# Both heads' scores of a unit in one PSUM bank where they fit, with one mask matmul for both

## What was changed

In units with 128 or 256 keys (qt 0 and 1) the scores of both heads go into the first bank of the pair, side by side; the second head's matmul no longer starts the bank anew, and one mask matmul whose moving operand is the mask read twice (128x2x128) adds to both diagonals. In units with 384 or 512 keys each head keeps its bank, and the two mask matmuls come after both score matmuls. The readers take the new places.

```diff
+            def one_bank(n):
+                return unit(n)[1] < 2
+
+            def scores(n):
+                slot = sc_slot("score", n)
+                return slot[:, 0, :].rearrange("p (e k) -> p e k", e=2) if one_bank(n) else slot
...
                     for e in range(2):
-                        mm(o[:, e, 0:keys], q_sb[:, g % 2, 2 * a + e, qt * P:(qt + 1) * P], k_sb[:, g, 0:keys],
-                           start=True, stop=False)
-                        last = mm(o[:, e, keys - P:keys], identb[:, :], mask[:, :], start=False, stop=True)
+                        mm(scores(n)[:, e, 0:keys], q_sb[:, g % 2, 2 * a + e, qt * P:(qt + 1) * P], k_sb[:, g, 0:keys],
+                           start=e == 0 or not one_bank(n), stop=False)
+                    if one_bank(n):
+                        last = mm(scores(n)[:, :, keys - P:keys], identb[:, :], mask[:, :].unsqueeze(1).broadcast_to([P, 2, P]),
+                                  start=False, stop=True)
+                    else:
+                        for e in range(2):
+                            last = mm(scores(n)[:, e, keys - P:keys], identb[:, :], mask[:, :], start=False, stop=True)
                     last.then_inc(scored.sem, 1)
...
-                        last = nc.scalar.activation(probs[:, n % 2, e, 0:keys], sc_slot("score", n)[:, e, 0:keys], ACT.Exp,
+                        last = nc.scalar.activation(probs[:, n % 2, e, 0:keys], scores(n)[:, e, 0:keys], ACT.Exp,
...
-                    V.tensor_reduce(nmax[:, n % 2, :], sc_slot("score", n)[:, :, 0:keys], AX.X, ALU.max, negate=True)\
+                    V.tensor_reduce(nmax[:, n % 2, :], scores(n)[:, :, 0:keys], AX.X, ALU.max, negate=True)\
```

More of the change, by code:

```diff
@@ L555, in score @@
                     sc_free(pe, i, "score", n)
-                    o, keys = sc_slot("score", n), P * (qt + 1)
+                    keys = P * (qt + 1)
                     if n % UPG == 0:
```

## The program it belongs to

```python
scores = einsum('bgrqd,bgkd->bgrqk', qg, k_states) / sqrt(dqk)
scores = where(causal, -inf, scores)          # causal = triu(ones, k=1)
attn = softmax(scores, axis=-1)
out = einsum('bgrqk,bgkv->bgrqv', attn, v_states)
x = x + out @ w_o
x = x + ssm_branch(ctx, layernorm(x))         # a scan over 512 positions, 16 states
x = x + ffn(layernorm(x))                     # weights rounded to blocks of 4-bit values
```

## Where the time went without the edit

| | before |
|---|---|
| time, median of 3 runs | 1334.79 us (1329.8 to 1340.65) |
| profiled execution: time / span | 1329.63 / 1327.8 us |
| TensorE matmuls busy, share of span | 1045.8 us, 79% |
| VectorE busy | 1006.4 us, 76% |
| ScalarE busy | 746.5 us, 56% |
| GpSimd busy | 472.7 us, 36% |
| score matmuls (L564), as executed | 512, 189.5 us |
| mask matmuls (L566) | 256, 58.6 us |
| row maxima (L1065) | 128, 104.3 us |
| 400 to 430 us, in attention: TensorE / VectorE / ScalarE busy | 27.35 / 29.95 / 25.18 us |

### Its profile

The page is one execution under the profiler, slowest core; times in us unless marked ns, Lnnn a source line. Parts: engine busy times, 40 slices in busy tenths (PEclk is TensorE's granted clock), DMA queues, the critical chain, the costliest instruction groups (busy, mean ns, idle before and its releaser), DMA issues. The chain is left out here.

```text
span 1327.8 us, 16178 instructions
## 1 busy us (share of the span) xinstructions
PE 1045.8 (79%) x5469; PEld 574.1 (43%) x5490; DVE 1006.4 (76%) x1006; ACT 746.5 (56%) x1495; POOL 472.7 (36%) x187
## 2 busy tenths in 40 slices
PE   6469887986889799588878967888942278999997
PEld 3135454533445454344555424555421133444443
DVE  2599898567989866798996679889898699544344
ACT  3478686437768754677776267778302143444442
POOL 0035454302555530165454004555565235101010
PEclk9679998997899899889989997999985589999999
DMA  9025554400855460075545206555700510202020
GB/s 305 1 47 109 106 120 94 113 0 16 191 104 103 96 143 2 8 167 105 114 88 127 76 8 147 116 111 104 195 20 32 192 41 0 96 1 95 0 95 32
DMA packets 35241, 116.86 MB, mean 88 GB/s; under 512 B 6352, under 2 KB 7120, under 8 KB 25952
## 3 DMA queue, kind: packets, MB, share of 16 engines
q0 software_dynamic: 9216, 67.11, 25.4%
q1 hardware_dynamic: 25952, 48.80, 10.9%
HBM read 36.21 MB, written 8.39 MB: 34 GB/s over the span
## 5 line engine op out<-in xcount | busy, mean ns | idle before, releaser
L1317 POOL TENSOR_TENSOR ring<-ring,c_sb 128x2048 f32<-128x2048 f32 x44 | 199.5, 4534 | 288.8 <-DVE ring L1097 262.3
L564 PE MATMUL SC<-k_sb,queries 128*128 128x512 f32 (+3 forms) x512 | 189.5, 481 | 25.5 <-ACT queries L806 15.9
L1097 DVE TENSOR_TENSOR_SCAN ring<-dA,ring 128x2048 f32<-128x2048 f32 x44 | 197.1, 4480 | 2.5 <-ACT dA L842 2.5
L842 ACT ACTIVATE dA<-dt,A 128x511 f32<-128x511 f32 x256 | 170.5, 722 | 5.4 <-DVE dA L1178 5.3
L830 ACT ACTIVATE probs<-SC,nmax 128x128 f32<-128x128 f32 (+3 forms) x256 | 132.6, 527 | 42.9 <-DVE nmax L1065 42.7
L604 PE MATMUL AV<-probsT,v_sb 128*64 128x128 f32 x1280 | 103.1, 292 | 60.9 <-DVE heads_out L1079 60.2
L806 ACT ACTIVATE probsT<-TR 128x512 f32<-128x512 f32 (+1 forms) x192 | 100.9, 528 | 70.1 <-PE TR L579 68.6
L1065 DVE TENSOR_REDUCE nmax<-SC 128x2 f32<-128x256 f32 (+3 forms) x128 | 104.3, 815 | 38.2 <-PE SC L566 38.0
L1521 DVE SCALAR_TENSOR_TENSOR hlo<-hid,hscale,hhi 128x512 f16<-128x512 f32 x64 | 68.6, 1080 | 83.8 <-ACT hhi L1580 83.7
L564 PEld LDWEIGHTS SC<-k_sb,queries 128*128 128x128 f32 x512 | 88.6, 208 | 76.1 <-issue 45.4
L579 PE MATMUL TR<-ident,probs 128*128 128x128 f32 x640 | 110.6, 289 | 10.8 <-DVE xs L1049 6.7
(11 more groups left out here) (195 smaller groups left out, 1915.9 us busy)
## 6 DMA issues: line engine op xcount, KB each, us to landing
y<-ring POOLq DMA_DIRECT2D x44, 1024.0 KB, 7.0
y<-padded POOLq DMA_DIRECT2D x20, 1024.0 KB, 7.3
xn<-in_x SPq DMA_DIRECT2D x5, 1024.0 KB, 5.1
zn<-x_scratch SPq DMA_DIRECT2D x5, 1024.0 KB, 7.7
xs<-in_x SPq DMA_DIRECT2D x4, 1024.0 KB, 10.9
queries<-rot SPq DMA_DIRECT2D x64, 64.0 KB, 2.0
x_scratch<-xs SPq DMA_DIRECT2D x4, 1024.0 KB, 5.0
chunk<-in_w_blocks SPq DMA_DIRECT2D x4, 1024.0 KB, 10.0
```

The source lines that it names most:

```text
L564: mm(o[:, e, 0:keys], q_sb[:, g % 2, 2 * a + e, qt * P:(qt + 1) * P], k_sb[:, g, 0:keys], start=True, stop=False)
L842: last = nc.scalar.activation(dA[s % 2][:, m, 1:S], dt[:, m, 1:S], ACT.Exp, scale=A[:, m, s:s + 1])
L1097: V.tensor_tensor_scan(r, dA[s % 2][:, :, :].rearrange("p m l -> p (m l)"), r, 0.0, ALU.mult, ALU.add)\
L1317: G.tensor_tensor(by_rows(ring[s % 3]), by_rows(ring[s % 3]), c_sb[:, s % 2, :].unsqueeze(1).broadcast_to([P, NI, S]), ALU.mult).then_inc( ...
```

## Timing with the edit

New time over old: 1.0037, so close to no change.

| | before | after |
|---|---|---|
| time, median of 17 runs each | 1330.52 us (1328.45 to 1340.65) | 1336.38 us (1330.08 to 1341.29) |
| profiled execution: time / span | 1329.63 / 1327.8 us | 1334.78 / 1333.0 us |
| mean granted TensorE clock, profiled execution | 0.914 | 0.909 |
| mask matmuls | 256, 58.6 us | 64 of 256 columns, 19.2 us, and 128 of 128 columns, 17.6 us |
| row maxima on VectorE | 128, 104.3 us | 128, 104.0 us |

The ratio of the times is 1.0037, with a 95% interval of 1.0020 to 1.0054: the kernel became slower by about 5 us, by the ratio, and by 5.9 us between the two medians. TensorE has 64 matmuls less to do, and the work of VectorE is the same.

A forecast was written before the change was run, and what follows sets the result against it. In attention TensorE and VectorE were taken as a nearly full ring, VectorE setting most of the pace. About 3 us from 24 waits and perhaps 2 us at attention's end made 4 to 5 us saved: 1330.5 us, range 1322 to 1338 us.

The forecast's parts named there:

- VectorE sets the pace in attention: Attention, 400 to 430 us: TensorE (27.35 us busy) and VectorE (29.95 us) nearly full; VectorE sets most of the pace.
- The saving per unit: Attention's 128 score units: 0.08 to 0.13 us each, by order in long and dropped matmul in short; 10 to 17 us TensorE time.
- the sum of the passes: Unit of 384 keys: two heads' fp32 passes 1.28 us, with 0.06 us per mask matmul, make 1.40 us.
- The gain on the path: Attention: about 3 us in VectorE's 24 waits, perhaps 2 us where TensorE is full at attention's end; 4 to 5 us, 0.3%.
- The 3 us for the 24 waits of VectorE: Attention: VectorE waits for masked scores in 24 of 128 units, 38.0 us in all; the saving shortens these by about 3 us.
- The failed step: Whole kernel: VectorE and ScalarE read as many elements as before, so the gains sum to 4 to 5 us.
- The rival that I named: Attention: both heads' scores finish together, VectorE's scan slips 0.1 us in 128 units, about 1348 us; slower by over 1%: 0.04.

## Review

### Why the prediction was wrong

The kernel became slower by 0.37% where a gain of 0.3% was forecast. 1336.38 us is inside the stated range of 1322 to 1338 us and within 1%, but on the other side. That it lies so near the forecast of 1330.5 us is luck in part: the forecast started from the median of three runs of the kernel before, 1334.79 us, and 17 runs put that kernel at 1330.52 us. A gain of 4 to 5 us would have given about 1326 us.

**The main cause of the outcome is TensorE's clock.** The granted clock fell to half in more of TensorE's waits for VectorE, and TensorE then did the next scores at half speed while VectorE stood waiting for them: 3.0 us lost at a single place. One wait of 2.65 us stands in each of the four batches of both kernels; behind it the clock fell in one batch before and in three after. The mean clock went from 0.9110 to 0.9052, and at equal clock the two kernels take the same time (1334.3 and 1334.4 us at 0.908). With four filler matmuls, whose result nobody reads, put into that wait in each batch, the changed kernel took 1331.45 us at a clock of 0.9103, as fast as the kernel before. The same four in the kernel before changed nothing that could be measured (ratio 0.9997).

Why the clock falls more often is not shown. VectorE sets the pace in attention, so most of TensorE's saved time became idle time: over the scans of batch 1 VectorE's busy time was 141.74 us before and 141.73 us after; 32 units shorter by 0.05 to 0.06 us are 1.6 to 1.9 us, an estimate from the starts of the rows, and only 0.38 us of it shortened the batch.

By the Trainium skill, in "TensorE: Matmul & The Clock Gate", section "What's actually happening", a monitor sets the clock by how busy TensorE has lately been, "the default state is throttled, and activity releases the throttle". The trace agrees: the low stretch from 855 to 860 us (0.50) begins in TensorE's wait of 2.65 us (0.83 from 853 to 854 us), and with filler work in that wait the clock stayed at 1.00. In three batches of the kernel before the clock also stayed at 1.00 through the same wait without filler work.

**That VectorE sets the pace in attention,** and that only a small part of TensorE's saving lies on the path, was right.

**The saving per unit, forecast at 0.08 to 0.13 us,** was too large: 0.06 us in a unit of 384 keys (1.56 to 1.50 us), and 0.05 us in one of 256 keys, from its first score to what follows (1.12 to 1.07 us). I had taken the 0.16 us between the sum of the passes (1.40 us) and the measured unit (1.56 us) for a loss that the order would remove; 0.10 us of it stayed. The forecast also gave the saving in the short units to the dropped matmul. With only the order changed and no matmul dropped, a unit of 256 keys took 0.98 us where it had taken 1.03 us and the whole change took 0.97 us, so the dropped matmul saves next to nothing beyond the order.

**The gain on the path, forecast at 4 to 5 us,** was mis-sized too. In batch 1, where the clock was alike, it is 0.38 us; four batches make about 1.5 us, an estimate. The 3 us for the 24 waits of VectorE also took the top of the saving, as 24 times 0.08 to 0.13 us are 1.9 to 3.1 us.

**The failed step** is the one from there to the sum: "VectorE and ScalarE read as many elements as before. The sum is 4 to 5 us". It held the speed of TensorE fixed, and so put a change of its clock at nothing without a reason. The profile before did show low stretches of the clock, a mean of 0.914, and waits of TensorE for VectorE of 60.2 us in all, and I drew nothing from them for the clock. The term that was missing is a loss of 4.6 to 4.8 us by the difference of the mean clocks, or of 6.4 us if the estimated gain of 1.5 us was there as well.

**The rival that I named,** a slip of VectorE's scans of 0.1 us in each of 128 units because both heads finish together, did not happen: with only the order changed (1338.32 us) the distances of the scans shrank by up to 0.12 us or stayed nearly everywhere, and grew by 1.2 to 2.9 us at seven places.

**What stays open.** TensorE's modelled busy share over the scans of batch 1 hardly differs between the kernel before (123.95 of 155.31 us) and after (123.35 of 154.93 us). The runs show that added work brings the clock back, not whether it is the amount of work in a stretch or the way the work lies in it that decides; the fillers changed both. Two results speak against the amount alone. The change in only 4 of the 32 units of a batch, at most about 0.2 us of TensorE time a batch by the same estimate, took the mean clock to 0.9071 and cost 3 us. And the order alone, which shortens each unit no more than the whole change, had the lowest clock (0.9037). Nor are the falls behind the wait of 2.65 us all: the filler in it removed the whole loss, but with the order alone the clock was also low at other places (0.66 from 336 to 346 us), and with a small filler in every unit the mean clock came back to 0.9111 and the ratio to 1.0008 though its profiled execution still had falls behind that wait. That the shared bank alone, in the short units, costs anything is not proven, as its interval of 0.9996 to 1.0037 holds 1.

### What to carry to other kernels

Before work is taken from TensorE, look at who sets the pace and at the granted clock: where TensorE already waits for another engine and the clock already falls now and then, time saved on it can become idle time, and a lower clock can cost more than the saving. Compare the clock of many runs beside their times, since one profile shows one draw. Where the loss is of this kind, a few matmuls of no use in the wait ahead of the critical work can be tried: here sixteen of them were worth 4.9 us in the changed kernel and nothing measurable in the kernel before.

### What the runs showed of the hardware

- Small changes move the clock much: altering 4 of 32 units changed the mean clock from 0.9110 to 0.9071 and cost 3 us, though in its trace no scan but one changed its distance by more than 0.07 us.
- The same program draws another clock in each run: the kernel before lay between 0.906 and 0.916 in 35 runs, and a thousandth of clock went with about 0.8 us (1.1 us in 23 later runs on another chip), so most of its spread of 1327.4 to 1337.1 us goes with the clock.
- The order of the changed kernel with 128 added matmuls of 256 columns took the time of the kernel before (ratio 1.0008, 0.9987 to 1.0028), and the same order without them was slower (1.0044, 1.0025 to 1.0063).
- Two bf16 matmuls of 128 columns back to back behind fp32 ones took 0.28 us and a single one of 256 columns 0.27 us, so joining them saved 0.01 us; putting a short bf16 matmul between two fp32 pairs cost 0.05 to 0.06 us a unit.
